# Carrying the running maximum of an edge softmax on one partition, and spreading it with a small matmul

### What is the reference?

```python
h = jnp.einsum('ni,hio->hno', x, W)                  # 4 heads x 64
e = attn_src[:, src_idx] + attn_dst[:, dst_idx]
e = jnp.where(e >= 0, e, NEG_SLOPE * e)
e = e * edge_weight[None, :]
e_exp = jnp.exp(e - jnp.max(e))
denom = jax.ops.segment_sum(e_exp.T, dst_idx, num_segments=num_nodes).T
alpha = e_exp / (denom[:, dst_idx] + 1e-10)
msg = h[:, src_idx] * alpha[..., None]
out = jax.vmap(lambda m: jax.ops.segment_sum(m, dst_idx, num_segments=num_nodes))(msg)
```

### What was edited?

The turned maxima of a group now land on one partition only: the matmul with a repeated column becomes a transpose into `ps[0:1, 2, :]`, and VectorE keeps the running maximum, not negated, in `rg` on partition 0. A second, new matmul (`spread`, a column of ones against that one number) puts it on all partitions in bank 5 of PSUM. TensorE issues it between the first and the second of the four matmuls that sum the group before. ScalarE waits for it and copies it twice, negated to `negR` and plain to `Rsb`, and waits for both copies before its exponentials. `negRlast` becomes `Rlast`, with the sign the other way. All else is the same.

```diff
-                pe.matmul(ps[:, 2, 0:P], rm[:, q % 2:q % 2 + 1].to_broadcast([P, P]), ident[:, :], start=True, stop=True).then_inc(S["max_turned"], 1)
+                pe.transpose(ps[0:1, 2, 0:P], rm[:, q % 2:q % 2 + 1], ident[:, :]).then_inc(S["max_turned"], 1)
+
+            def spread(q, ready):
+
+                pe.wait_ge(S["running_max"], ready)
+                if ready is n:
+                    pe.wait_ge(S["exp_ready"], n)
+                pe.matmul(ps[:, 5, 0:1], ones[:, :], rg[:, q % 2:q % 2 + 1], start=True, stop=True).then_inc(S["max_spread"], 1)
...
-                add_messages(p).then_inc(S["summed_last"], 1)
+                add_messages(p, [0])
+                between()
+                add_messages(p, range(1, TILES)).then_inc(S["summed_last"], 1)
...
+            spread(0, 3)
             turn(1, 3)
...
-                sums(q)
+                sums(q, lambda: spread(q + 1, n) if g is None or g + 1 < NG else None)
...
-                act.activation(f[:, p:p + 1], negRlast[:, bass.ds(b, 1)], ACT.Exp, bias=negR[:, p:p + 1], scale=-1.0).then_inc(S[done], 1)
+                act.activation(f[:, p:p + 1], Rlast[:, bass.ds(b, 1)], ACT.Exp, bias=negR[:, p:p + 1]).then_inc(S[done], 1)
...
-                act.activation(negRlast[:, bass.ds(b, 1)], negR[:, p:p + 1], ACT.Copy).then_inc(S[fdone], 1)
+                act.activation(Rlast[:, bass.ds(b, 1)], Rsb[:, p:p + 1], ACT.Copy).then_inc(S[fdone], 1)
...
-                act.wait_ge(S["running_max"], n3)
+                act.wait_ge(S["max_spread"], n)
+                act.activation(negR[:, p:p + 1], ps[:, 5, 0:1], ACT.Copy, scale=-1.0).then_inc(S["max_copied"], 1)
+                act.activation(Rsb[:, p:p + 1], ps[:, 5, 0:1], ACT.Copy).then_inc(S["max_copied"], 1)
                 act.wait_ge(S["summed_last"], n3)
+                act.wait_ge(S["max_copied"], copies)
...
-                before = -LOWEST if ready == 3 else negR[:, (q + 1) % 2:(q + 1) % 2 + 1]
-                dve.tensor_scalar(rj[:, :], ps[:, 2, 0:P], -1.0, before, ALU.mult, ALU.min, accum_out=negR[:, q % 2:q % 2 + 1]).then_inc(S["running_max"], 1)
+                before = LOWEST if ready == 3 else rg[:, (q + 1) % 2:(q + 1) % 2 + 1]
+                dve.tensor_scalar(rj[:, :], ps[0:1, 2, 0:P], before, LOWEST, ALU.max, ALU.max, accum_out=rg[:, q % 2:q % 2 + 1]).then_inc(S["running_max"], 1)
```

More of the change, by code:

```diff
@@ L140, in gps_layer @@
         rm = sb("rm", [P, 2])
-        rj = sb("rj", [P, P])
+        rg = sb("rg", [1, 2])
+        rj = sb("rj", [1, P])
+        Rsb = sb("Rsb", [P, 2])
         negR = sb("negR", [P, 2])
-        negRlast = sb("negRlast", [P, NB])
+        Rlast = sb("Rlast", [P, NB])
         fsc = sb("fsc", [P, 2])
@@ L179, in gps_layer @@
                      "ek_taken context_summed context_taken c2_multiplied c2_taken mix_multiplied mix_added "
-                     "edge_max logit_sum logit_leaky logit_weighted max_turned running_max exp_ready messages_ready columns_last columns_block attn_dst_last "
+                     "edge_max logit_sum logit_leaky logit_weighted max_turned running_max max_spread "
+                     "max_copied exp_ready messages_ready columns_last columns_block attn_dst_last "
                      "attn_dst_block onehot_last onehot_block summed_last summed_block added_last added_block "
@@ L343, in _ @@
             gp.memset(et[:, :, :], LOWEST).then_inc(S["constants_ready"], 1)
-            gp.memset(negRlast[:, :], -LOWEST).then_inc(S["constants_ready"], 1)
+            gp.memset(Rlast[:, :], LOWEST).then_inc(S["constants_ready"], 1)
             gp.memset(fsc[:, :], 0.0).then_inc(S["constants_ready"], 1)
@@ L349, in _ @@
             for name, c in dict(attn_dst_last=1, logit_sum=1, logit_leaky=1, logit_weighted=1, edge_max=1, max_turned=2, running_max=2,
-                                exp_ready=3, messages_ready=3, onehot_last=3, summed_last=4, factor_last=4,
+                                exp_ready=3, max_spread=3, max_copied=3, messages_ready=3, onehot_last=3, summed_last=4, factor_last=4,
                                 max_kept_last=4, added_last=5, columns_block=1, attn_dst_block=1, onehot_block=1, summed_block=1,
@@ L468, in turn, with add_messages, sums @@
                 pe.wait_ge(S["edge_max"], ready)
-                pe.matmul(ps[:, 2, 0:P], rm[:, q % 2:q % 2 + 1].to_broadcast([P, P]), ident[:, :], start=True, stop=True).then_inc(S["max_turned"], 1)
-            def add_messages(p):
-                for k in range(TILES):
+                pe.transpose(ps[0:1, 2, 0:P], rm[:, q % 2:q % 2 + 1], ident[:, :]).then_inc(S["max_turned"], 1)
[4 more added lines that the diff above has]
+                pe.matmul(ps[:, 5, 0:1], ones[:, :], rg[:, q % 2:q % 2 + 1], start=True, stop=True).then_inc(S["max_spread"], 1)
+            def add_messages(p, tiles=range(TILES)):
+                for k in tiles:
                     m = pe.matmul(ps[:, 3 + p, 0:ROW], oh[:, p, k, :], msg[:, p, k, :], start=(k == 0), stop=(k == TILES - 1))
                 return m
-            def sums(q):
+            def sums(q, between):
                 _, start, last = blocks_of(pe, regs, q)
@@ L625, in _ @@
             act.wait_ge(S["ranges_loaded"], 32)
-            n, n3, n5, cursor, blocks, joined = registers(act, 4, 3, 5, 0, 1, 1)
+            n, n3, n5, copies, cursor, blocks, joined = registers(act, 4, 3, 5, 5, 0, 1, 1)
             regs = [registers(act, 0, 0, 0) for _ in range(LISTS)]
@@ L676, in step @@
                 rescale(fsc, p, last, "factor_last", n5, "max_kept_last")
-                for r in (n, n3, n5):
-                    act.reg_add(r, r, 1)
+                for r, by in ((n, 1), (n3, 1), (n5, 1), (copies, 2)):
+                    act.reg_add(r, r, by)
             act.wait_ge(S["masks_ready"], 2)
@@ L686, in _ @@
             act.wait_ge(S["max_kept_first"], joined)
-            act.activation(Fin[:, :], negRlast[:, :], ACT.Exp, bias=negR[:, (NG - 1) % 2:(NG - 1) % 2 + 1], scale=-1.0).then_inc(S["final_factors"], 1)
+            act.activation(Fin[:, :], Rlast[:, :], ACT.Exp, bias=negR[:, (NG - 1) % 2:(NG - 1) % 2 + 1]).then_inc(S["final_factors"], 1)
             act.wait_ge(S["c2_multiplied"], 2)
```

### What did one profiled run look like?

How to read it: one execution, slowest core, us unless ns; L and a number is a source line. 1 busy time by engine, 2 the same in 40 slices (tenths; PEclk the granted TensorE clock), 3 DMA queues, 4 the chain that set the end, 5 groups by cost and what they waited for, 6 DMA issues and landing times.

```text
span 818.0 us, 18313 instructions
## 1 busy us (share of the span) xinstructions
PE 666.8 (82%) x4271; PEld 548.8 (67%) x4272; DVE 593.3 (73%) x1631; ACT 224.4 (27%) x817; POOL 467.2 (57%) x512
## 2 busy tenths in 40 slices
PE   3799687776878786878886878788859989999995
PEld 2577575554656564756675666666648879999994
DVE  7566268666767685867686868687789973989895
ACT  1132512111222122213232323232333423323331
POOL 5134246777777777777777777777721350333332
PEclk9899888887787678778677978686888989999998
DMA  7264325655556565656555555566410001000000
GB/s 212 58 181 75 87 72 114 138 138 136 134 135 143 131 139 134 140 133 138 137 135 134 139 135 138 132 138 140 108 35 1 1 12 71 33 26 27 27 27 22
DMA packets 104859, 82.97 MB, mean 101 GB/s; under 512 B 67133, under 2 KB 91566, under 8 KB 104561
## 3 DMA queue, kind: packets, MB, share of 16 engines
q0 software_dynamic: 18816, 52.21, 24.9%
q1 hardware_dynamic: 85873, 29.16, 16.8%
HBM read 74.47 MB, written 6.84 MB: 99 GB/s over the span
## 4 chain that ended last, share of the span: by engine, by line
PE 28%; issue 21%; DVE 17%; POOL 14%; DMA 11%; DVEq 5%; SPq 2%; ACT 1%; ACTq 0%; POOLq 0%
POOL G L380 13%; DMA G<-htab,srcr 9%; PE ps L552 8%; PE ps L565 8%; PE ps L414 4%; PE ps L474 4%; DVE msg L921 3%; PE ps L420 2%; DVEq L228 2%; DVE wprod L1079 1%; DMA x<-in_x 1%; DVE oh L983 1%; DVE G L1062 1%; DVE x L1066 1%; DVE x L1019 1%
## 5 line engine op out<-in xcount | busy, mean ns | idle before, releaser
L380 POOL DMA_INDIRECT G<-htab,srcr x392 | 372.9, 951 | 150.7 <-issue 127.7
L474 PE MATMUL ps<-msg,oh 128*128 128x260 f32 x784 | 265.9, 498 | 78.4 <-DVE oh L983 76.8
L474 PEld LDWEIGHTS ps<-msg,oh 128*128 128x128 f32 x784 | 183.0, 245 | 116.2 <-issue 83.3
L921 DVE TENSOR_TENSOR msg<-G,ps 128x1024 f32<-128x1024 f32 x98 | 118.7, 1212 | 29.1 <-issue 28.1
L552 PEld LDWEIGHTS ps<-xnT,w 128*128 128x128 f32 x800 | 98.3, 201 | 3.8 <-issue 1.8
L552 PE MATMUL ps<-xnT,w 128*128 128x128 f32 x800 | 98.8, 285 | 2.1 <-ACT wide L712 1.6
L656 ACT ACTIVATE msg<-et,negR 128x16 f32<-128x16 f32 x98 | 30.1, 308 | 224.2 <-DVE rj L915 178.7
L565 PE MATMUL ps<-w,wide 128*128 128x256 f32 x400 | 90.4, 380 | 1.0 <-DVE acc L1086 1.0
L565 PEld LDWEIGHTS ps<-w,wide 128*128 128x128 f32 x400 | 74.3, 190 | 10.2 <-issue 1.3
L393 POOL TENSOR_SCALAR G<-acc,mw 128x256 f32<-128x256 f32 x25 | 23.1, 923 | 99.6 <-DVE mw L1119 90.4
L983 DVE TENSOR_TENSOR oh<-ps,dmr 128x512 f32<-128x512 f32 x98 | 67.2, 686 | 17.0 <-issue 16.8
(11 more groups left out here) (135 smaller groups left out, 722.5 us busy)
## 6 DMA issues: line engine op xcount, KB each, us to landing
dstb<-dstu_d SPq DMA_DIRECT2D x98, 128.0 KB
G<-htab,srcr POOLq DMA_INDIRECT x392
htab<-hst SPq DMA_DIRECT2D x25, 130.0 KB, 2.8
out<-G SPq DMA_DIRECT2D x24, 128.0 KB, 1.7
x<-in_x SPq DMA_DIRECT2D x4, 640.0 KB, 8.0
w<-in_L_ffn_w SPq DMA_DIRECT2D x4, 512.0 KB
kq<-w_d SPq DMA_DIRECT2D x1, 1600.0 KB, 6.4
dmr<-dstm_d SPq DMA_DIRECT2D x98, 2.0 KB
```

The source lines that it names most:

```text
L380: gp.indirect_dma_start(G[:, q % RING, k, :], None, htab, bass.IndirectOffsetOnAxis(ap=srcr[:, q, k:k + 1], axis=0)).then_inc(s_g[q % RING ...
L474: m = pe.matmul(ps[:, 3 + p, 0:ROW], oh[:, p, k, :], msg[:, p, k, :], start=(k == 0), stop=(k == TILES - 1))
L921: dve.tensor_tensor(msg[:, p, :, 0:HF].rearrange("p k (h o) -> p k h o", h=HEADS), G[:, q % RING, :, 0:HF].rearrange("p k (h o) -> p k h o ...
```

### What were the times without the change?

| | before |
|---|---|
| median of three runs | 819.26 us (818.26 to 820.17) |
| profiled execution | 820.17 us, its span 818.0 us |
| PE busy | 666.8 us (82%) |
| DVE busy | 593.3 us (73%) |
| ACT busy | 224.4 us (27%) |
| POOL busy | 467.2 us (57%) |
| mean granted TensorE clock | 0.849 of full speed |

### What was predicted before the run?

The prediction took GpSimd's gathers to bound the kernel (372.9 + 127.7 = 500.6 us), with the added delay mostly hidden in the consumers' room. It summed 819.3 + 1 and predicted 820.3 us, range 817 to 829 us.

### Did it help?

Change in run time: +0.94%.

| | before | after |
|---|---|---|
| median | 820.0 us of 17 runs (818.26 to 823.42) | 829.03 us of 17 runs (820.99 to 834.16) |
| ratio after / before | | 1.0094, 95% interval 1.0072 to 1.0116 |
| profiled span | 818.0 us | 829.2 us |
| PE busy | 666.8 us | 698.8 us |
| ACT busy | 224.4 us | 247.1 us |

The change costs 0.94%. The ratio leaves out one of the 17 runs of the changed kernel, 834.16 us, which was in a slower state of the chip with a granted clock of 0.823. The time lies at the very top of the range: the median is 829.03 us against 829 us, and by the ratio on the 819.3 us that the forecast started from it is 827.0 us. The likeliest case, no measurable change, did not come about.

A forecast was written before the change was run, and what follows sets the result against it.

The forecast's parts named there:

- The likeliest case: Whole kernel: time within 0.2% of before, chance 0.43; slower by over 0.2% had 0.40, faster 0.17.
- GpSimd sets the pace, and the consumers have room: Edge groups: GpSimd's gathers take 5.11 us a group of four; VectorE waits 27.1 us for rows, leaving consumers some room.
- The turning matmul isn't on the path, and is at most halved: TensorE, each group: two passes of 352 ns, at most halved, work that isn't on GpSimd's path.
- The spreading matmul is out at 353.47, a quarter of the sums and 0.2 us: TensorE, group read: first tile of sums, 0.85 us, ends at 353.27; spreading matmul estimated at 0.2 us more.
- 0.50 us of the estimate: ScalarE, after the spreading matmul: two copies near 0.20 us and 0.1 us for handing over, to 353.97.
- forecast 0.26 us of room: Group read: second exponential ends at 354.44 us, 0.26 us before the messages want it; whole 1.39 us addition hidden.
- 1.65 us of room in the group that was read: Before the change: second exponential ended at 353.05 us, messages using it began at 354.70, so 1.65 us of room.
- What is left is start and drain, about 1 us: Start and drain of the run: the remaining cost, about 1 us, added to 819.3.
- The slow side: Groups: if room is smaller than the delay, 0.2 us a pair over 49 pairs gives 10 us, so 829 us.

### Why was the prediction right in its range and wrong in its likeliest case?

**The main cause.** The change puts two delays into the loop that leads from one group's messages to the next: TensorE's sums get longer, because a new small matmul stands between them, and ScalarE's exponentials start later, because they wait for it. Together they use up the room that the consumers had behind GpSimd's gathers. With both put into the kernel before, and nothing else of the change, the time was 829.44 us against 829.03 us for the change; with the longer sums on TensorE alone it was 821.74 us, with the late exponentials alone 823.44 us, against 820 us before. In the profiled runs either delay alone left the gathers where they were (470.9 and 470.6 us from the 17th to the last, 470.8 us before); with both it took them 478.0 us, and in the changed kernel 476.9 us.

**"GpSimd sets the pace, and the consumers have room": right before the change, and after it no longer everywhere.** In the kernel before, gathers and their transfers made up 31% of the chain of work that ended last between 360 and 600 us, and a kernel with only the turning matmul shortened (the maxima not repeated on the other partitions) took 819.63 us, no gain. After the change the gathers still follow one another at 1.251 us in the median, but 11 of them come late, up to 1.6 us each, and lose 7.3 us together; before it was 4 and 0.9 us. VectorE's waits for gathered rows in that stretch of the run, 27.1 us before, fell by 13.0 us with the longer sums alone and by 14.3 us with the late exponentials alone, and to 5.0 us in the changed kernel. So some 22 us were absorbed as forecast; that the loss is what went beyond them is the reading that fits these numbers.

**"The turning matmul isn't on the path, and is at most halved": right, and smaller than that.** Its passes went from two with a mean of 352 ns to one with a mean of 336 ns, but the weight load of the next matmul starts only when it is nearly done. From the weight load of the turning matmul to that of the next, the traces show a mean of 0.63 us before and 0.55 us after, 0.08 us saved a group.

**"The spreading matmul is out at 353.47, a quarter of the sums and 0.2 us": the mis-sized term.** The spreading matmul is the new one that puts the maximum on all partitions. The estimate put 1.05 us between the start of the sums and its end; its 0.2 us rested on no row, and its 0.85 us on a group that ran in part at the high clock. In the changed kernel it is 1.71 us at the low clock (353.13 to 354.84): 1.21 us for the first tile, whose second pass no longer overlaps a third, and 0.50 us more until the spreading matmul is through. The second exponential then ends 2.56 us behind the start of the sums where the estimate had 2.02 us and the messages left 2.28 us. The forecast 0.26 us of room was a lack of 0.28 us. At the high clock, where 69 of the groups' sums start, the spreading matmul is out after 0.98 us (358.51 to 359.49), so there the estimate held. Yet the groups in which the messages start less than 0.1 us behind the exponentials went from 5 to 51 of 96, and 30 of them are groups at the high clock. The 1.65 us of room in the group that was read was typical of the kernel before (median 1.67 us), but it held some of VectorE's own waiting for gathered rows: between the maximum and the messages this was 0.29 us a group in the mean before and 0.05 us after. As the loop ran later that waiting went, and the room with it; the estimate held it fixed. The two copies on ScalarE were no problem: they start 0.07 us apart, and from the end of the spreading matmul to the exponentials it is 0.37 us, less than the 0.50 us of the estimate.

**The missing term: the sums themselves.** The sum of the prediction charged the spreading matmul only to ScalarE's side. It stands in TensorE's own stream as well and stretches the eight passes of a group's sums from 3.80 to 4.61 us at the low clock and from 1.99 to 2.49 us at the high one. Alone this costs 0.24%, as the room covers most of it; beside the late exponentials it adds the step from 0.44% to 1.14% (823.44 to 829.44 us). Which side the spreading matmul stands on doesn't help: ahead of the sums it gave 830.09 us, behind them 1039.42 us.

The Trainium skill, "TensorEngine Tiling (Array Packing)", section "Key Properties", says that a change of the tiling mode drains TensorE. Whether the spreading matmul, which has one row where its neighbours have 128, counts as such a change no run here shows. A standstill of that kind is in the trace: ahead of its weight load TensorE's weight loads stand still for 0.34 us at the high clock and 0.67 us at the low one, 93 times and 39.4 us in all between 130 and 600 us. The weight load of the other matmul with one row, behind the transposition, does likewise, 80 times and 39.6 us in all. That the one row is the reason wasn't tried apart.

**"What is left is start and drain, about 1 us": too small.** The way from the last gather to the last messages grew from 7.0 to 11.0 us. There no gather hides the longer loop, and that alone is more than a third of the 11.2 us by which the profiled span grew. With either delay alone, where the gathers lost nothing, this way grew as well: to 9.1 us with the longer sums and to 10.0 us with the late exponentials.

**The slow side** was named as a loss of 0.2 us in each pair of groups and 829 us, if the room should be smaller than the delay. That is the size that came, but in part by luck: the 0.2 us was worked out from no row, and the groups didn't share the loss evenly. The 177th of 392 gathers started at the same time in both kernels, and the last one 5.5 us later, and 4.0 us came in the drain. Why the second half has less room stays open. Of the 24 groups that reach over more than one block of nodes, and so need more work of VectorE and ScalarE, 18 are in the second half, but that wasn't tried apart.

### What carries over to other kernels?

When a stage is paced by one engine and another's waits for it are short, treat those waits as a budget for the whole loop, and don't count them a second time in the room before a later step of the same engine. Add up every delay that the change puts between one round's product and the next, on all engines, before setting it against them. A tiny matmul put into a running stream can cost its issuer more than its own passes: here it was 0.81 us at the low clock against 0.58 us of passes, so count the lost overlap of the weight loads too, at both clock levels. The shares of the chain that ended last name the path and not the price: two kernels with TensorE's sums at the top of it, at 30.1% and 33.9%, lost 0.24% and 0.94%. The short turning matmul, on an engine that didn't set the pace, bought nothing.

### What did the runs show that was not expected?

- A matmul of 1 row by 128 columns with one moving column, fp32, takes two passes of 287 ns each and lengthens the stream around it by 0.50 us at the high clock (1.99 to 2.49 us) and 0.81 us at the low one (3.80 to 4.61 us).
- One delay of 1.4 us in 98 groups (137 us in sum) cost 3.4 us, in the profiled run all of it behind the last gather. The changed kernel with the spreading matmul moved behind the sums cost 219 us, or 2.2 us a group, with a granted clock of 0.746 in place of 0.841.
- The changed kernel's runs scatter more: from 820.99 to 832.29 us without the slowest of 17, where the kernel before had 818.26 to 823.42 us. It isn't shown that the missing room is the reason, as the kernel with the spreading matmul ahead of the sums, also about 1% slower, had 827.77 to 832.86 us in 6 runs.
